# Attention and a routed mixture of experts: from three stages in a row to one interleaved order of uses

## What was changed

The batches are now outside and the head pairs inside. One list, `order()`, names every use of a PSUM slot and the work beside it for all 32 units, and all engines walk through it. From unit 8 on the units hold the value products of one tile (V, T, D: down, transposes, up), in units 9 to 18 also the experts' work by eight tiles (X, G, H, Y: transposes in, gate and up, transposes of the hidden values, down), and from unit 20 on the final products by four tiles (F). The last eight value tiles follow behind the units. The norm's later quarters (N) and the router's logits (L) lie in unit 0. Four items of a unit instead of two have their scores copied to bf16 by ScalarE before VectorE marks them. The hidden values are handled in 96 rows without padding. Weights of all head pairs are loaded once; the weighing of the two experts' rows and the last addition move from VectorE to GpSimd.

```diff
+GROUP = 8
+GROUPS = FLOW // GROUP
+MOE_UNIT = 9
 RING = 2
+SENDS = 4
...
+LEAD = 3
+FINAL = 4
+FINALS = TILES // FINAL
...
-COPIED = [3, 7]
+COPIED = [3, 5, 7, 9]
...
+LATE = [1, 10, 0]
...
-USES = [0, 1, 2, 3, "Q", 4, 5, 6, 7, 8, 9, "K", 10, 11]
-LATE = [0, 9]
...
+def order():
+    out = []
+    for u in range(UNITS):
+        b, hp = u // PAIRS, u % PAIRS
+        turns = u - PAIRS - 1
+        tile = u - PAIRS
+        m = u - MOE_UNIT
+        moe = 0 <= m < GROUPS
+        here = [[] for _ in range(ITEMS)]
+        if tile >= 0:
+            here[9].append(("V", tile))
+        if turns >= 0:
+            here[1].append(("T", turns))
+            here[5].append(("D", turns))
+        if moe:
+            here[3].append(("X", m))
+            here[7] += [("G", 2 * m), ("G", 2 * m + 1)]
+            here[9].append(("H", m))
+            here[11].append(("Y", m))
+        if b and hp == 0:
+            here[4].append(("S", b - 1))
+        for g in range(FINALS):
+            if u == final_unit(g):
+                here[6].append(("F", g))
+        if u == 0:
+            here[1].append(("N", 1))
+            here[2].append(("L", 0))
+            here[4].append(("N", 2))
+            here[5].append(("L", 1))
+            here[7].append(("N", 3))
+            here[8].append(("L", 2))
+            here[10].append(("L", 3))
+        if u == 1:
+            here[1].append(("route", 0))
+            here[8].append(("route", 1))
+        if u == 2:
+            here[1].append(("route", 2))
+            here[6].append(("R", 0))
+        for n in range(ITEMS):
+            out.append(("item", ITEMS * u + n))
+            if n == 3 and u + 1 < UNITS:
+                out.append(("Q", u + 1))
+            if n == 9 and u + 1 < UNITS:
+                out.append(("K", u + 1))
+            out += here[n]
+    last = TILES - PAIRS
+    out += [("T", last - 1), ("D", last - 1), ("F", 5), ("S", BATCH - 1)]
+    for t in range(last, TILES):
+        out.append(("V", t))
+        if t > last:
+            out.append(("T", t - 1))
+        if t > last + 1:
+            out.append(("D", t - 2))
+        if t == last + 6:
+            out.append(("F", 6))
+    out += [("T", TILES - 1), ("D", TILES - 2), ("D", TILES - 1), ("F", 7)]
+    return out
+def final_unit(g):
+    first = MOE_UNIT + GROUPS + 1
+    return max(first + g, FINAL * (g + 1) + PAIRS) if g < 5 else None
+SLOTTED = ("item", "Q", "K", "N", "L", "R", "V", "T", "D", "X", "G", "H", "Y")
+ORDER = order()
+TAKEN = [use for use in ORDER if use[0] in SLOTTED]
+def slot_of(use):
+    return TAKEN.index(use) % SLOTS
...
+            def load(m):
+                if m == 0:
+                    for r in range(SENDS):
+                        sp.wait_ge(sent[r], 32 * (TILES // SENDS))
+                else:
+                    sp.wait_ge(xgT_ps, m)
+                rows = routed[GROUP * P * m:GROUP * P * (m + 1), :].rearrange("(w p) e -> p w e", p=P)
+                sp.dma_start(xg[:, :, :], rows).then_inc(xg_in, 16)
+            def store(m):
+                sp.wait_ge(yo_ready, m + 1)
+                rows = expert_out[GROUP * P * m:GROUP * P * (m + 1), :].rearrange("(w p) e -> p w e", p=P)
+                sp.dma_start(rows, yo[:, :, :]).then_inc(yo_stored, 16)
...
+            pool.wait_ge(list_zero, 16)
+            for t in range(TILES):
+                r = t % SENDS
+                if t >= SENDS:
+                    pool.wait_ge(sent[r], 32 * (t // SENDS))
...
+            def weigh(g):
+                r = g % RING
+                w = top_w[:, :, FINAL * g:FINAL * (g + 1)].rearrange("p k t -> p t k").unsqueeze(3).to_broadcast([P, FINAL, TOP, EMB])
+                pool.wait_ge(fetched[r], 16 * FINAL * TOP * (g // RING + 1))
+                pool.wait_ge(weights_ready, 2)
+                nc.gpsimd.tensor_tensor(yg[:, r, :, :, :], yg[:, r, :, :, :], w, ALU.mult).then_inc(weighted, 1)
+                pool.wait_ge(weighted, g + 1)
+                if g >= 3:
+                    pool.wait_ge(o_ready, g - 2)
+                nc.gpsimd.tensor_tensor(moe[g % 3], yg[:, r, :, 0, :], yg[:, r, :, 1, :], ALU.add).then_inc(moe_ready, 1)
+            def add_input(g):
+                tiles_ = slice(FINAL * g, FINAL * (g + 1))
+                pool.wait_ge(fin2_ready, g + 1)
+                nc.gpsimd.tensor_tensor(x_sb[:, tiles_, :], x_sb[:, tiles_, :], moe[g % 3], ALU.add).then_inc(o_ready, 1)
...
+            probabilities(0)
+            probabilities(1)
+            for g in range(2):
+                fetch(g)
+                weigh(g)
+            add_input(0)
+            fetch(2)
+            weigh(2)
+            add_input(1)
+            add_input(2)
+            probabilities(2)
+            fetch(3)
+            weigh(3)
+            add_input(3)
+            fetch(4)
+            weigh(4)
+            fetch(5)
+            weigh(5)
+            add_input(4)
+            fetch(6)
+            weigh(6)
+            fetch(7)
+            add_input(5)
+            probabilities(3)
+            weigh(7)
+            add_input(6)
+            add_input(7)
...
+            for at in range(len(ORDER) + LEAD):
+                if at < len(ORDER):
+                    copy(*ORDER[at])
+                if at >= LEAD and ORDER[at - LEAD][0] == "item":
+                    exps(ORDER[at - LEAD][1])
...
+            def slot_free(use):
+                g = TAKEN.index(use)
+                if g < SLOTS:
+                    return
+                kind, idx = TAKEN[g - SLOTS]
+                if kind == "item":
+                    pe.wait_ge(masked_ready, idx + 1)
+                elif kind in ("Q", "K"):
+                    pe.wait_ge(qk_ready, 2 * idx + "QK".index(kind) + 1)
...
+                elif kind == "V":
+                    if idx == 0:
+                        pe.wait_ge(val_w_in, 32)
+                    for half in range(2):
+                        ins = nc.tensor.matmul(ps[:, at + half * BANK:at + (half + 1) * BANK], xnT[:, P * idx:P * (idx + 1)],
+                                               wvd_sb[:, half * BANK:(half + 1) * BANK], start=True, stop=True)
+                    ins.then_inc(vd_ready, 1)
+                elif kind == "T":
+                    pe.wait_ge(vs_ready, idx + 1)
+                    for k in range(PAIRS):
+                        ins = nc.tensor.transpose(ps[:, at + k * P:at + (k + 1) * P], vs[:, idx % RING, k * P:(k + 1) * P], ident[:, :])
+                    ins.then_inc(vT_ps, 1)
+                elif kind == "D":
+                    pe.wait_ge(vT_ready, idx + 1)
+                    for k in range(PAIRS):
+                        ins = nc.tensor.matmul(ps[:, at:at + EMB], vT[:, idx % RING, k * P:(k + 1) * P], wvu_sb[:, k, :],
+                                               start=(k == 0), stop=(k == PAIRS - 1))
+                    ins.then_inc(delta_ready, 1)
+                elif kind == "X":
+                    if idx == 0:
+                        pe.wait_ge(route_ready, 1)
+                        pe.wait_ge(moe_w_in, 32)
+                    pe.wait_ge(xg_in, 16 * (idx + 1))
+                    for w in range(GROUP):
+                        ins = nc.tensor.transpose(ps[:, at + w * P:at + (w + 1) * P], xg[:, w, :], ident[:, :])
+                    ins.then_inc(xgT_ps, 1)
+                elif kind == "G":
+                    m, half = idx // 2, idx % 2
+                    if half == 0:
+                        pe.wait_ge(xgT_ready, m + 1)
+                        experts = nc.values_load_multi_w_load_instructions(
+                            expert_of[0:1, GROUP * m:GROUP * (m + 1)], engines=[mybir.EngineType.PE], min_val=0, max_val=EXPERTS - 1,
+                            skip_runtime_bounds_check_because="GpSimd takes the minimum with the last expert")[1]
+                    for j in range(4):
+                        w = 4 * half + j
+                        ins = nc.tensor.matmul(ps[:, at + 256 * j:at + 256 * j + 2 * INNER], xgT[:, w, :],
+                                               gate_up_sb[:, bass.ds(experts[w], 1), :].rearrange("p a c -> p (a c)"), start=True, stop=True)
+                    ins.then_inc(gu_ready, 1)
+                elif kind == "H":
+                    pe.wait_ge(hmid_ready, 2 * idx + 2)
+                    for w in range(GROUP):
+                        ins = nc.tensor.transpose(ps[0:INNER, at + w * P:at + (w + 1) * P], hid[:, w, :], ident[:, :])
+                    ins.then_inc(hT_ps, 1)
+                elif kind == "Y":
+                    pe.wait_ge(hT_ready, idx + 1)
+                    for w in range(GROUP):
+                        ins = nc.tensor.matmul(ps[:, at + w * P:at + (w + 1) * P], hT[0:INNER, w, :],
+                                               down_sb[0:INNER, bass.ds(experts[w], 1), :].rearrange("p a c -> p (a c)"), start=True, stop=True)
+                    ins.then_inc(down_done, 1)
...
+            def gate(idx):
```

(206 more changed lines are left out.)

755 lines of the change are left out of this document (254 added, 501 removed).

## What the kernel has to compute

```python
xn = layernorm(x)                                   # x: 4 x 1024 x 128
# attention, 16 heads of 64
scores = einsum('nbsd,nbSd->nbsS', K, Q) / sqrt(64) # K, Q = xn @ WK, xn @ WQ
scores = triu(scores)
scores = where(scores == 0, finfo(float32).min, scores)
attn = softmax(scores, axis=-1)
v_down = einsum('nbss,nbsd->nbsd', attn, xn @ WV_down)   # only the diagonal of attn
s = xn + mean(einsum('nbsd,nde->nbse', v_down, WV_up), axis=0)
# mixture of experts: 16 experts, inner width 96, the two best of each token
vals, idx = top_k(softmax(xn @ gate_w.T), 2); vals /= sum(vals)
h_e = silu(xn @ gate_proj[e].T) * (xn @ up_proj[e].T)
moe = sum_e rw[t, e] * (h_e @ down_proj[e].T)       # rw: vals at idx, else 0
out = x + s * silu(moe)
```

## Baseline

| | |
|---|---|
| time, median of 3 runs | 1017.86 us (1014.82 to 1020.39) |
| profiled execution: time, span | 1011.4 us, 1009.7 us |
| TensorE matmul busy | 918.1 us (91%) |
| TensorE weight load busy | 528.5 us (52%) |
| VectorE busy | 851.1 us (84%) |
| ScalarE busy | 663.4 us (66%) |
| GpSimd busy | 205.6 us (20%) |
| mean granted TensorE clock | 0.986 |

### One profiled run, no edit

The page is one execution under the profiler, slowest core; times in us unless marked ns, Lnnn a source line. Parts: engine busy times, 40 slices in busy tenths (PEclk is TensorE's granted clock), DMA queues, the critical chain, the costliest instruction groups (busy, mean ns, idle before and its releaser), DMA issues.

```text
span 1009.7 us, 13913 instructions
## 1 busy us (share of the span) xinstructions
PE 918.1 (91%) x3777; PEld 528.5 (52%) x3778; DVE 851.1 (84%) x1941; ACT 663.4 (66%) x1511; POOL 205.6 (20%) x394
## 2 busy tenths in 40 slices
PE   3998799999999999999999999999994898899998
PEld 2644344444444444444444444444443777677777
DVE  7599989999999999999999999999995766466665
ACT  2386677777777877787787777777874666222222
POOL 2000014500212221111222110000000200555553
PEclk9799999999999999999999999999997999999999
DMA  9411111111122222112222211112212443111111
GB/s 310 133 43 43 47 43 43 43 48 43 52 59 84 68 59 58 53 53 59 63 89 56 60 54 42 48 43 80 47 43 82 131 126 105 51 48 44 46 46 40
DMA packets 119916, 67.77 MB, mean 67 GB/s; under 512 B 72224, under 2 KB 113184, under 8 KB 115488
## 3 DMA queue, kind: packets, MB, share of 16 engines
q1 hardware_dynamic: 104224, 53.24, 18.4%
q0 software_dynamic: 4096, 8.40, 2.8%
q10 hardware_dynamic: 11520, 5.25, 1.9%
HBM read 16.52 MB, written 50.33 MB: 66 GB/s over the span
## 4 chain that ended last, share of the span: by engine, by line
PE 65%; issue 8%; DVE 4%; ACT 3%; DMA 1%; POOL 0%; SPq 0%; ACTq 0%; DVEq 0%; POOLq 0%
PE ps L712 35%; PE ps L667 9%; PE ps L832 6%; PE ps L818 5%; PE ps L778 3%; PE ps L825 3%; ACT kz L538 3%; DVE masked L958 2%; PE ps L789 2%; PE ps L717 2%; PE ps L773 1%; PE ps L784 1%; DVE zero_mark L947 1%; ACT ex L594 0%; DMA exps_dram<-ex 0%
## 5 line engine op out<-in xcount | busy, mean ns | idle before, releaser
L712 PE MATMUL ps<-qT,kz 128*128 128x512 f32 (+3 forms) x1536 | 571.2, 507 | 39.6 <-DVE nmax L958 25.8
L594 ACT ACTIVATE ex<-masked,nmax 128x512 f32<-128x512 f32 (+7 forms) x512 | 392.3, 768 | 22.3 <-DVE nmax L958 8.4
L712 PEld LDWEIGHTS ps<-qT,kz 128*128 128x128 f32 x1536 | 257.1, 191 | 284.3 <-issue 201.7
L958 DVE CUSTOM_DVE_ANT_0 masked<-ps,zero_mark 128x512 f32<-128x512 f32 (+7 forms) x512 | 369.5, 750 | 9.3 <-DVE zero_mark L947 8.7
L947 DVE TENSOR_SCALAR zero_mark<-ps 128x1024 bf16<-128x1024 f32 (+3 forms) x320 | 299.7, 953 | 38.5 <-PE ps L717 36.7
L446 POOL COPY all_nmax<-nmax 128x16 f32<-128x16 f32 x32 | 6.7, 209 | 601.9 <-ACT ex L594 601.9
L717 PE MATMUL ps<-tri_bf,ident_bf 128*128 128x128 bf16 x512 | 112.2, 219 | 0.0
L581 ACT ACTIVATE copied_sc<-ps 128x896 bf16<-128x896 f32 x64 | 51.9, 811 | 86.2 <-PE ps L717 86.2
L538 ACT ACTIVATE kz<-ps 64x1024 f32<-64x1024 f32 x64 | 65.2, 1018 | 58.4 <-PE ps L667 58.1
L655 ACT ACTIVATE ex<-ps 128x1024 f32<-128x1024 f32 x32 | 32.8, 1024 | 97.5 <-PE ps L825 97.5
L594 ACT ACTIVATION_READ_ACCUMULATOR ex<-masked,nmax 128x1 f32 x512 | 96.3, 188 | 0.0
(11 more groups left out here) (112 smaller groups left out, 702.3 us busy)
## 6 DMA issues: line engine op xcount, KB each, us to landing
exps_dram<-ex SPq DMA_DIRECT2D x32, 1024.0 KB, 3.9
routed_dram<-zero_row SPq DMA_DIRECT2D x1, 5120.0 KB, 25.8
xg<-routed_dram SPq DMA_DIRECT2D x80, 64.0 KB, 1.9
expert_out_dram<-qT ACTq DMA_DIRECT2D x80, 64.0 KB, 1.6
x_sb<-x_dram SPq DMA_DIRECT2D x4, 512.0 KB, 6.3
out_dram<-prod SPq DMA_DIRECT2D x32, 64.0 KB, 1.6
gate_up_sb<-gate_up_dram SPq DMA_DIRECT2D x1, 1536.0 KB, 6.7
down_sb<-down_dram SPq DMA_DIRECT2D x1, 1024.0 KB, 8.8
```

Source lines behind the costliest of these rows:

```text
L594: ins = nc.scalar.activation(ex[:, s, h * SEQ + P * i:(h + 1) * SEQ], masked[:, n % MASKED, off:off + width(i)], ACT.Exp, bias=nmax[:, s, ...
L712: nc.tensor.matmul(ps[:, at + lo:at + hi], kz[:, s, h, P * i:P * (i + 1)], qT[:, s, P * i + lo:P * i + hi], start=True, stop=lo > 0)
L958: ins = nc.vector.tensor_tensor_reduce(out=masked[:, n % MASKED, off:off + width(i)], in0=ps[:, slot * 2 * BANK + off:slot * 2 * BANK + of ...
```

## Forecast, written ahead of the run

The prediction took TensorE as the bound, with 92 us idle. From 1018 us, less 13, 20 and 36, plus 20 and 15, it reached 984, then about 16 less: 968 us, between 935 and 1000.

## Timing with the edit

New time over old: 1.0976, so slower.

The change makes the kernel slower: 1115.4 us (1113.46 to 1116.79) against 1016.34 us, a ratio of 1.0976 (95% interval 1.0921 to 1.1031). The profiled execution spans 1111.7 us, 102 more than before.

What follows compares the result with a forecast made beforehand.

Steps and rivals of the forecast that it cites:

- TensorE is the bound, and hiding value products behind attention gives nothing by itself: Whole kernel: TensorE busy 918.1 of 1009.7 us, so only 92 us idle and its own work can be won.
- 20 of the 50 us of idle TensorE in attention come back: Attention stage: two more copied scores per unit take some 29 us off VectorE, giving back 20 us of TensorE's idle time.
- Runs of eight transposes and batched products save 36 us of TensorE's work: Experts' work: 160 transposes in runs of eight save 24 us, batched gate and down products perhaps 12.
- In the ten expert units TensorE waits for a mark and a maximum: Units with experts' work: two uses between items cost about 1.8 us, twice; 36 us at worst, 20 taken.
- The 13 us around the experts go: Around the experts: TensorE's 13 us of idle time there disappear.
- The end exposes the last probabilities, 15 us: End of kernel: the last batch's diagonals and probabilities come before its eight value tiles, adding 15 us.
- The start and shorter queues give another 16 us: Norm's later quarters inside the first unit and ScalarE's and VectorE's shorter queues give about 16 us of remaining idle time.
- a broken lookahead, doubled by in-order queues: 24 later units: stalls of 48 us, 20 more on expert units, exposed tail; about 1030 us, chance of slower 0.09.

## Looking back

### Why the prediction was wrong

**The main cause.** The kernel got 99 us slower (1115.4 against 1016.3 us). The largest part, 59 us, is the order in which VectorE serves the four PSUM slots inside the units of attention that carry other work. Where two other uses of slots stand between two items of scores, the second item behind them needs the slot of the item ahead of them, so TensorE can't go on before VectorE has freed that slot. VectorE was told to mark the next item first, whose scores TensorE had not yet made. Each such place stops TensorE for 2.06 us, twice in each of the ten units with experts' work, and in eight of the ten the clock falls to its lower level at one of them. With the marks of those two items put behind the freeing in all units, and nothing else changed, the kernel took 1056.6 us and an expert unit 36.6 us instead of 41.4. Of the 59 us, 45 come from the ten expert units (4.8 each, in two of them 3.1) and 12 from twelve of the units behind them (0.8 to 1.1 each).

**The other causes.** Unit 24 took 45.6 us, against 27.7 next to it, because ScalarE waited 17.24 us in program order for final rows that GpSimd fetched too late. With these rows fetched ahead of the third batch's probabilities the kernel took 1100.3 us, 15 less. The two edits together gave 1040.1 us. The end had TensorE idle while the last batch's probabilities were made. With four value tiles, whose probabilities had long been there, held back for that stretch, the kernel took 1026.0 us, another 14 less. Of the 99 us, 88 are so traced by runs (59, 15 and 14). The last 11 or so were not isolated. In the trace with all three edits the fourth unit still ends 7 us later than before (148.3 us against 141.0). A value tile adds 4.9 us to a unit, where it took 4.4 in its own stage, and the stretch behind the units takes 63 us for twelve tiles, which at 4.4 us each would make 53.

Step by step:

- *TensorE is the bound, and hiding value products behind attention gives nothing by itself.* Right. Units of attention without other work stayed at 22.3 us (22.2 before). What left the end (187 us) came back in the units, with 93 us on top. This step should have set the forecast, since it leaves almost no gain to weigh against new waits.
- *20 of the 50 us of idle TensorE in attention come back, because two more copied scores relieve VectorE.* Wrong, the term is 0. The relief was real and rightly sized, 33 us against 29 forecast (VectorE busy for 755.1 us with four copied items, 788.2 with two). But with two copied items instead of four the kernel took 1116.5 us, the same, and units without other work 22.3 us. TensorE's wait for a masked maximum in such a unit, 0.65 us at one item before and 0.66 after, did not shrink with VectorE's load; with VectorE's order changed such a unit took 22.0 us.
- *Runs of eight transposes and batched products save 36 us of TensorE's work.* Wrong in size, because sums over groups were taken for time. The 280 ns and more of a single transpose overlapped with the matmuls of other tiles in the old pipeline: between 763 and 870 us of the kernel before, the groups of matmuls add up to 133 us, but their union, TensorE's busy time, is 85.71. TensorE's total busy time went up by 14 us, with more of it at the lower clock. With all three edits, at a mean clock of 0.988 against 0.986 before, it is 908.2 us against 918.1, so what batching saved is nearer to 10 us than to 36.
- *In the ten expert units TensorE waits for a mark and a maximum, 1.8 us twice; 36 us at worst, 20 taken.* The mechanism was right and its size too small: 2.06 us twice, in every one of the ten units, so 41 us. The prediction added 0.95 and 0.75, which is 1.70 and not 1.8, and these are means over items of all widths; at the two places the mark and the maximum took 0.96 and 1.08 us, and 1.23 and 0.81. The clock adds some 1.7 us to TensorE's busy time in eight of the units (33.90 us against 32.21 in one with the same waits and a clock of 1.00), and 3.4 us of other waits come beside it. The worst case was the plain case, as nothing could fill the wait: the item has no other slot to go to.
- *The 13 us around the experts go, the wait for the first routed rows among them.* The wait of 11.2 us went: TensorE waits for no routed rows anywhere in the kernel with the change. But eight tiles of experts' work add 13.7 us to a unit, 137 us in all, where the experts' stage with its 13 us of idle time took about 107 (763 to 870 us of the kernel before, some 10 us of value products among them). With VectorE's order put right they add 9.7 us to a unit, 97 in all, so even then nothing is won there.
- *The end exposes the last probabilities, 15 us.* Right in place and about right in size: filling it with other tiles gained 14 us. But that wasn't the whole end. 60 us stand behind unit 31, the last, where eight tiles at 4.4 us make 35.
- *The start and shorter queues give another 16 us.* Wrong in sign. The first scores begin 6 us earlier (25 us against 31), but the first four units, with parts of the norm and the router's logits inside, take 125 us instead of 110, so 9 us are lost by their end. Shorter queues gave nothing that a unit without other work shows.
- *Nothing was priced for ScalarE's queue.* It cost 15 us in one single unit. The prediction named this way to a slower kernel (a broken lookahead, doubled by in-order queues), at 1030 us and with a chance of 0.09; it came to 1115. Its own terms didn't give 1030: with nothing won back, 48, 20 and 15 us on top of 1018 make 1101.

The Trainium skill, on the page "PSUM — Partial Sum Buffer", section "Engine vs sequencer instructions", calls the queues of ScalarE, VectorE and GpSimd strict FIFO. The traces agree in two places: VectorE sits idle for 2.49 us before a mark with the maximum of the item before at hand, and ScalarE for 17.24 us ahead of exponentials that stand behind a tanh.

TensorE's granted clock is 0.96 in eight expert units with two waits of 2.06 us each, 1.00 in two more with the same waits, and 1.00 in all ten without them. In the 17 us behind the last unit, where TensorE has long waits, it is 0.77, and 1.00 with the held tiles in that stretch. The two levels are 1.2 and 2.4 GHz. The Trainium skill, on the page "TensorE: Matmul & The Clock Gate", section "What's actually happening", says that the throttled clock is the default and that activity releases it. The falls behind idle stretches agree with that, though not every wait of 2.06 us was followed by one.

What stays open is how the last 11 us divide, and what a value tile would cost inside a unit with another spread of its three uses. Neither was tried.

### What to carry to other kernels

Before work is moved beside an engine, read whether that engine has idle time there. Here it was busy for 95% of the stage, so there was little to win and each new wait cost time. When uses are inserted into a ring of slots, count the lookahead that is left at each place, and let the engine that frees a slot do so before it waits for the producer's next result; that order alone was worth 59 us. Check every in-order queue for an item that waits on a slow engine ahead of urgent work, and keep work that is ready and independent for the stretch in which the last dependency is resolved.

### What the runs showed of the hardware that was not expected

Short waits can cost more than their own length when the clock falls behind them. Two waits of 2.06 us and their consequences made an expert unit 4.8 us longer, as TensorE's matmuls in it took 33.90 us of busy time at a granted clock of 0.96, against 31.98 at 1.00. In the two units where the clock stayed at 1.00 they cost 3.1 us. Overlapped small matmuls also hide most of their recorded duration: 256 transposes of 278 ns each, in runs of eight, take 34.3 us of busy time, or 134 ns each, so a mean duration is no price for one more matmul.
